# Expert tiles ordered by group, and the final sum spread over the tile loop

### What is the reference?

```python
x = x + attn(cond(x, itok_B_0_7, w1), wq, wk, wv, wp)      # (128, 32, 256)
x = x + ffn(cond2(x, itok_B_1_198, w2), router_w, gate_w, up_w, down_w)

# ffn: B, T, D, F, E, K = (.., .., 256, 96, 16, 2)
probs = softmax(einsum('btd,de->bte', h, router_w))
routing_weights, routing_idx = top_k(probs, K)             # 2 of 16 experts
routing_weights = routing_weights / sum(routing_weights)
g, u = einsum('btd,edf->ebtf', h, gate_w), einsum('btd,edf->ebtf', h, up_w)
expert_out = einsum('ebtf,efd->ebtd', silu(g) * u, down_w)
out = einsum('ebtd,bte->btd', expert_out, combine)
```

### What does the change do?

The tiles' table is made anew. A tile stands in the order of the group of tokens with whose rows it begins, and by expert inside a group. VectorE keeps the fill count of every expert after every group, counts the tiles begun, and finds each tile's expert and first row from one row of 128 cells; two small TensorE operations bring both onto one partition. Most of it is done in the last iterations of the attention stage, and constants for it are made by GpSimd in iteration 3. With this order the tiles numbered below `fin_at(q)` hold all rows of the group of `q`.

The final sum has six buffers in place of sixteen, apart from the weights. In the tile loop ScalarE issues load `q` in step `fin_at(q) + 7` (2 more for odd `q`), once the earlier tiles' scatters have landed; VectorE adds in the steps `+ 11` and `+ 12`; ScalarE issues the store in step `+ 14`. `fin_at` is 23, 31, 39, 47, 55, 63, 71 and 79 for the eight groups. The steps of loads are thus 30, 32, 38, 40 and so on to 78, 80, 86, 88, and the loop of tiles has 82 steps. SyncE's loop over tiles is unrolled.

```diff
+FIN_BUFS = 6
+CELLS = GROUPS * E
+FIN_LOAD = 7
+FIN_ADD = 11
+FIN_STORE = 14
...
+    def all_put(eng, n):
+
+        for j in range(DEEP):
+            eng.wait_ge(y_put[j], 16 * ((n - j + DEEP - 1) // DEEP))
+
+    def begun_by(g):
+
+        return (TOPK * GT * (g + 1) + E * (P - 1)) // P
+
+    def fin_at(q):
+
+        return begun_by(q * TF // TG)
...
-            for j in range(DEEP):
-                sp.wait_ge(y_put[j], 16 * ((EXPERT_TILES - j + DEEP - 1) // DEEP))
-
-            for q in range(FIN):
-                sp.dma_start(fin[q], y_v[:, q * TF:(q + 1) * TF, :, :]).then_inc(fin_in[q], 16)
...
-            for q in range(FIN):
+            def load_fin(q):
+
+                all_put(act, fin_at(q))
+                if q >= FIN_BUFS:
+                    act.wait_ge(fin_ok, q - FIN_BUFS + 1)
+                act.dma_start(fin[q % FIN_BUFS], y_v[:, q * TF:(q + 1) * TF, :, :]).then_inc(fin_in[q], 16)
+
+            def store_out(q):
+
                 act.wait_ge(fin_ok, q + 1)
                 act.dma_start(out_v[:, q * TF:(q + 1) * TF, :], X[:, q * TF:(q + 1) * TF, :]).then_inc(out_put, 16)
+
+            for k in range(EXPERT_TILES + FIN_STORE + 2 * TG // TF):
+                if k < EXPERT_TILES + LAG:
+                    step(k, k % DEEP, k // DEEP, None)
+                for q in range(FIN):
+                    if k == fin_at(q) + FIN_LOAD + 2 * (q % (TG // TF)):
+                        load_fin(q)
+                    if k == fin_at(q) + FIN_STORE + 2 * (q % (TG // TF)):
+                        store_out(q)
...
+            for k in range(EXPERT_TILES + FIN_ADD + 2 * TG // TF):
+                if k < EXPERT_TILES + LAG:
+                    step(k, k % DEEP, k // DEEP, None)
+                for q in range(FIN):
+                    at = fin_at(q) + FIN_ADD + 2 * (q % (TG // TF))
+                    if k == at:
+                        add_first(q)
+                    if k == at + 1:
+                        add_second(q)
...
+            def count_tiles(g0, g1):
+
+                n = g1 - g0
+                new, old = begun[:, g0 + 1:g1 + 1, :], begun[:, g0:g1, :]
+                v.scalar_tensor_tensor(out=new, in0=filled[:, g0 + 1:g1 + 1, :], scalar=1.0 / P, in1=up[:, :].unsqueeze(1).to_broadcast([P, n, E]), op0=ALU.mult, op1=ALU.add)
...
+                for i, step_ in enumerate((1, 2, 4)):
+                    v.tensor_tensor(cum[(i + 1) % 2][:, g0:g1, E // 2:], cum[i % 2][:, g0:g1, E // 2:], cum[i % 2][:, g0:g1, E // 2 - step_:E // 2 + E - step_], ALU.add)
+                    dve.drain()
...
+                if it == GROUPS:
+                    prepare_tables()
...
+                if it == GROUPS + 1:
+                    count_tiles(0, GROUPS - 1)
...
+            place_pads()
+            count_tiles(GROUPS - 1, GROUPS)
+            make_tables()
...
+            t_.transpose(ps_pt[0:1, 0:P], my_row[:, :], ident[:, :]).then_inc(row_ready, 1)
...
+            t_.matmul(ps_o[0:1, 0:WORDS], my_expert[:, :], word_of[:, :], start=True, stop=True).then_inc(words_ready, 1)
```

More of the change, by code:

```diff
@@ L151, in build_in @@
     den = sb("den", [P, TG])
-    filled = sb("filled", [P, E])
+    filled = sb("filled", [P, GROUPS + 1, E])
     pos = sb("pos", [P, TG, E])
@@ L163, in build_in @@
     FIN_WORDS = TF * TOPK * D
-    fin = [arena[:, i * FIN_WORDS:(i + 1) * FIN_WORDS].rearrange("p (t k d) -> p t k d", t=TF, k=TOPK) for i in range(FIN)]
+    fin = [arena[:, PAD_AT + i * FIN_WORDS:PAD_AT + (i + 1) * FIN_WORDS].rearrange("p (t k d) -> p t k d", t=TF, k=TOPK) for i in range(FIN_BUFS)]
     xe = [hrow[:, 0, i // TOPK, i % TOPK, :] for i in range(DEEP)]
@@ L176, in build_in @@
     sel = sb("sel", [P, E])
-    cnt = sb("cnt", [P, E])
-    cum = [sb(f"cum{i}", [P, E // 2 + E]) for i in range(2)]
     tile_no = sb("tile_no", [P, EXPERT_TILES])
     live = sb("live", [P, EXPERT_TILES])
[L181 to L188, removed]
+    part_no = sb("part_no", [P, 1])
+    up = sb("up", [P, E])
+    begun = sb("begun", [P, GROUPS + 1, E])
+    cum = [sb(f"cum{i}", [P, GROUPS, E // 2 + E]) for i in range(2)]
+    ends = sb("ends", [P, GROUPS, E])
+    row_jump = sb("row_jump", [P, GROUPS, E])
+    expert_jump = sb("expert_jump", [P, GROUPS, E])
+    jump = sb("jump", [P, GROUPS, E])
+    past = sb("past", [P, CELLS])
+    passed_by = [sb(f"passed_by{i}", [P, CELLS]) for i in range(2)]
+    my_no = sb("my_no", [P, 1])
+    my_row = sb("my_row", [P, 1])
+    my_expert = sb("my_expert", [P, 1])
+    place_of = sb("place_of", [P, WORDS, PACK])
+    word_of = sb("word_of", [P, WORDS])
+    first_row = sb("first_row", [1, EXPERT_TILES], i32)
+    expert_of = sb("expert_of", [1, WORDS], i32)
     bank = [ctx.enter_context(nc.psum_tensor(f"bank{i}", [P, 512], fp32)) for i in range(8)]
@@ L213, in build_in @@
     scattered = [sem(f"scattered{i}") for i in range(2)]
-    gu_in, dw_in, pad_ok, padi_ok, padded, first_row_ok, expert_ok = [
-        sem(n) for n in ("gu_in", "dw_in", "pad_ok", "padi_ok", "padded", "first_row_ok", "expert_ok")]
+    gu_in, dw_in, pad_ok, padi_ok, padded, table_ok, my_row_ok, my_expert_ok, row_ready, words_ready, first_row_ok, expert_ok = [
+        sem(n) for n in ("gu_in", "dw_in", "pad_ok", "padi_ok", "padded", "table_ok", "my_row_ok", "my_expert_ok", "row_ready", "words_ready", "first_row_ok", "expert_ok")]
     xe_in = [sem(f"xe_in{i}") for i in range(DEEP)]
@@ L243, in since @@
         eng.wait_ge(s, k - ago + first)
-    def tiles(eng, step, begin=None):
-        for i in range(2):
-            got = begin(i) if begin else None
-            for j in range(DEEP):
[L250 to L257, removed]
     def put_before(eng, j, i, ago):
@@ L263, in put_before @@
             eng.wait_ge(y_put[(j - ago) % DEEP], 16 * turn)
-    def registers(eng, name, n, i):
-        turn = i if isinstance(i, int) else "n"
-        return [eng.alloc_register(f"{name}{m}_{turn}") for m in range(n)]
+    def all_put(eng, n):
[5 more added lines that the diff above has]
+        return begun_by(q * TF // TG)
     out_v = out.rearrange("(t b) s d -> (b s) t d", b=BT)
@@ L393, in first_rows, with load_row @@
             def first_rows(i):
[L394 to L401, removed]
+                n = min(DEEP, EXPERT_TILES - DEEP * i)
+                rows = [sp.alloc_register(f"row{m}_{i}") for m in range(n)]
+                sp.load(rows, first_row[0:1, DEEP * i:DEEP * i + n])
                 return [sp.snap(r, donate=True, min_val=0, max_val=E * PITCH - P) for r in rows]
-            def load_rows(k, j, i, row):
-                if isinstance(k, int) and k >= EXPERT_TILES:
-                    return
+            def load_row(k, row):
                 since(sp, hh_ok, k, DEEP)
-                sp.dma_start(xe[j], routed[bass.ds(row[j], P), :]).then_inc(xe_in[j], 16)
-            tiles(sp, load_rows, first_rows)
-            for j in range(DEEP):
-                sp.wait_ge(y_put[j], 16 * ((EXPERT_TILES - j + DEEP - 1) // DEEP))
-            for q in range(FIN):
-                sp.dma_start(fin[q], y_v[:, q * TF:(q + 1) * TF, :, :]).then_inc(fin_in[q], 16)
+                sp.dma_start(xe[k % DEEP], routed[bass.ds(row, P), :]).then_inc(xe_in[k % DEEP], 16)
+            rows = first_rows(0)
+            for i_ in range(2):
+                sp.wait_ge(scattered[i_], 16 * TOPK * TILES // 2)
+            sp.wait_ge(padded, 16)
+            for k in range(EXPERT_TILES):
+                if k and k % DEEP == 0:
+                    rows = first_rows(k // DEEP)
+                load_row(k, rows[k % DEEP])
             sp.wait_ge(out_put, 16 * (TILES // TF))
@@ L454, in _ @@
             g_.iota(pad_at[:, 0:1], [[0, 1]], base=0, channel_multiplier=PADS, allow_small_or_imprecise_dtypes=True)
-            g_.iota(tile_no[:, :], [[1, EXPERT_TILES]], base=0, channel_multiplier=0, allow_small_or_imprecise_dtypes=True)
-            g_.memset(cum[0][:, :], 0.0)
-            g_.memset(cum[1][:, :], 0.0)
             g_.memset(eighth[:, :], 1.0)
-            g_.memset(ek_all[:, :, :], 0.0)
-            for i in range(PACK):
-                g_.memset(place_of[:, i:i + 1], float(E ** i))
             g_.iota(expert_no[:, :], [[1, E]], base=0, channel_multiplier=0, allow_small_or_imprecise_dtypes=True)
-            g_.iota(filled[:, :], [[PITCH, E]], base=0, channel_multiplier=0, allow_small_or_imprecise_dtypes=True)
+            g_.iota(filled[:, 0, :], [[PITCH, E]], base=0, channel_multiplier=0, allow_small_or_imprecise_dtypes=True)
             for i in range(2):
@@ L470, in _, with table_constants @@
             g_.affine_select(out=eighth[:, :], in_=eighth[:, :], compare_op=ALU.is_ge, fill=0.0, base=P // E - 1, pattern=[[P // E, E]], channel_multiplier=-1)
+            def table_constants():
+                g_.iota(tile_no[:, :], [[1, EXPERT_TILES]], base=0, channel_multiplier=0, allow_small_or_imprecise_dtypes=True)
+                g_.iota(part_no[:, :], [[0, 1]], base=0, channel_multiplier=1, allow_small_or_imprecise_dtypes=True)
```

(117 more changed lines are left out.)

### What did one profiled run look like?

One profiled execution on the slowest core, in us unless ns is written; L12 is line 12 of the kernel. 1 busy time (PEld: TensorE's weight loads), 2 busy tenths in 40 slices (PEclk: granted clock), 3 DMA queues, 4 the chain that ended last, 5 costly groups with the idle time before them and its releaser, 6 DMA issues.

```text
span 412.5 us, 10274 instructions
## 1 busy us (share of the span) xinstructions
PE 310.9 (75%) x3266; PEld 233.1 (57%) x3281; DVE 257.2 (62%) x880; ACT 250.7 (61%) x589; POOL 212.1 (51%) x258
## 2 busy tenths in 40 slices
PE   3866998989898989989674601999999999991000
PEld 1433555758575666757453500998999899880000
DVE  2654386899999999897874382344444444440865
ACT  9263678787888979788765600466666666660000
POOL 7263324234574747576537662266776676673000
PEclk9699899999999999999995755799999999996555
DMA  6625465635556472636666867466666666523999
GB/s 204 192 83 129 99 127 117 135 74 120 134 160 131 116 185 52 175 82 184 154 167 177 224 213 246 114 180 173 178 187 185 175 171 192 161 61 106 370 399 348
DMA packets 76900, 68.89 MB, mean 167 GB/s; under 512 B 41002, under 2 KB 65967, under 8 KB 76720
## 3 DMA queue, kind: packets, MB, share of 16 engines
q1 hardware_dynamic: 65008, 43.76, 43.5%
q0 software_dynamic: 7296, 20.02, 13.2%
q10 hardware_dynamic: 4544, 4.46, 3.2%
HBM read 35.36 MB, written 30.62 MB: 160 GB/s over the span
## 4 chain that ended last, share of the span: by engine, by line
PE 22%; issue 21%; DVE 16%; POOL 14%; DMA 10%; ACT 8%; SPq 4%; DVEq 3%; POOLq 1%; ACTq 1%
POOL y_d L555 11%; SPq L416 4%; DMA arena<-y_d 4%; PE bank L1267 3%; PE bank L1303 3%; PE bank L1239 2%; PE bank L1150 2%; PE bank L1252 2%; PE bank L1173 2%; POOL routed L516 2%; PE bank L1188 2%; DMA qT<-in_L_cond_weights,ids 2%; ACT cen L592 1%; ACT cen L601 1%; DVE amax L839 1%
## 5 line engine op out<-in xcount | busy, mean ns | idle before, releaser
L555 POOL DMA_INDIRECT y_d<-cen,di x79 | 77.6, 983 | 47.5 <-issue 33.4
L516 POOL DMA_INDIRECT routed<-hrow,posi x64 | 64.3, 1005 | 18.8 <-issue 16.8
L1095 DVE SCALAR_TENSOR_TENSOR kT<-kT,hrow,bank 128x96 f32<-128x96 f32 x79 | 24.8, 314 | 71.2 <-ACT kT L775 71.2
L1409 PE MATMUL bank<-arena,qT 128*128 x316 | 66.6, 334 | 0.1
L497 POOL TENSOR_TENSOR sc<-sc,mx 128x512 f32<-128x512 f32 x28 | 29.4, 1050 | 43.5 <-DVE mx L900 43.3
L1409 PEld LDWEIGHTS bank<-arena,qT 128*128 128x128 f32 x316 | 51.1, 195 | 0.5 <-issue 0.5
L1419 PE MATMUL bank<-arena,sc 96*128 x158 | 47.3, 381 | 0.0
L1403 PE MATMUL bank<-ident,hrow 128*128 128x128 f32 x158 | 31.3, 281 | 18.8 <-DMA hrow<-routed 18.8
L780 ACT ACTIVATE cen<-bank 128x256 f32<-128x256 f32 x79 | 30.3, 383 | 23.6 <-PE bank L1419 23.4
L770 ACT ACTIVATE qT<-bank 128x256 f32<-128x256 f32 x79 | 30.0, 379 | 19.7 <-PE bank L1403 19.7
L1403 PEld LDWEIGHTS bank<-ident,hrow 128*128 128x128 f32 x158 | 22.6, 145 | 27.1 <-DMA hrow<-routed 19.2
(11 more groups left out here) (178 smaller groups left out, 690.3 us busy)
## 6 DMA issues: line engine op xcount, KB each, us to landing
hrow<-routed SPq DMA_DIRECT2D x79, 129.0 KB, 2.5
arena<-y_d SPq DMA_DIRECT2D x16, 512.0 KB, 12.4
v_d<-v_sb SPq DMA_DIRECT2D x8, 544.0 KB, 3.9
vx<-v_d SPq DMA_DIRECT2D x32, 136.0 KB, 3.4
X<-in_x SPq DMA_DIRECT2D x8, 512.0 KB, 4.0
out_x<-X ACTq DMA_DIRECT2D x16, 256.0 KB, 8.8
arena<-kT SPq DMA_DIRECT2D x60, 64.0 KB
arena<-in_L_ffn_gate_w SPq DMA_DIRECT2D x4, 384.0 KB
```

The source lines that it names most:

```text
L516: g_.indirect_dma_start(routed, bass.IndirectOffsetOnAxis(ap=posi[g % 2][:, t, k:k + 1], axis=0), hrow[:, g % 2, t, k, :], None).then_inc( ...
L555: g_.indirect_dma_start(y_d, bass.IndirectOffsetOnAxis(ap=di[:, n:n + 1], axis=0), ye[n], None, bounds_check=Y_ROWS - 1, oob_is_err=False) ...
L1095: v.scalar_tensor_tensor(out=hh[n % 2], in0=sg[n % 2], scalar=xe[n][:, D + 1:D + 2], in1=bank[2 + n % 2][:, F:2 * F], op0=ALU.mult, op1=AL ...
L1409: last = t_.matmul(bank[2 + n][:, 0:2 * F], xeT[n][:, c, :], gu[:, c, bass.ds(expert(k - 1), 1), :].rearrange("p o f -> p (o f)"), start=( ...
```

### How fast was the old version?

| | |
|---|---|
| median time of 3 runs | 415.44 us (412.89 to 419.49) |
| the profiled execution's own time | 414.24 us |
| its span | 412.5 us |
| TensorE busy | 310.9 us (75%) |
| VectorE busy | 257.2 us (62%) |
| ScalarE busy | 250.7 us (61%) |
| GpSimd busy | 212.1 us (51%) |
| mean DMA rate | 167 GB/s |

### What did the forecast say?

The prediction took the DMA engines to bound the final stage, about 35 us, and TensorE to be busy throughout the tile loop. Its terms: 415.4 - 25 + 3 + 2 + 1 = 396 us, with 388 to 406 us 8 times in 10.

### Did it help?

New time over old: 0.9503, so faster.

The changed kernel takes 394.62 us (median of 10 runs, 391.94 to 398.67), the kernel before 415.1 us in the same comparison (10 runs, 411.92 to 419.49). The ratio is 0.9503, with a 95% interval of 0.9466 to 0.954: faster by 5.0%. The span of the profiled execution, whose own time is 391.52 us, is 389.7 us, where 412.5 us stood. That execution was the fastest of the changed kernel, some 3 us under its median, so its parts add up to a little more than the gain of the medians (22.8 us against 20.5 us).

The account below looks back on a forecast made before the run.

Parts of the forecast that it names:

- The stretch behind the tiles: After the last expert tile: two load issues, a landing, two sums and a store, 10 us where 35 us stood.
- The store's 3 us: After the last expert tile: the final store takes about 3 us of the 10 us that stay there.
- 3 for full DMA engines: In the expert tile loop: 27 us of moved transfers just fit 28 us of idle DMA share, with 3 us of stretch.
- 2 for issues and sums: In the expert tile loop: added ScalarE issues and VectorE sums cause bubbles that busy TensorE can't make good, 2 us.
- the moved transfers fit into the idle share: Under the expert tiles: 27 us of moved full-share transfers just fit into 28 us of idle share over 70 us.
- The constants and the counting of tiles: In the attention stage, ahead of the first tile: making constants and counting tiles costs 1 us.
- The strongest way to the other side: In the tile loop: late loads stall VectorE and ScalarE 52 us, TensorE idle; 420 us or more; chance of slower 0.04.

### Why was the prediction right?

The prediction said 396 us (388 to 406); 394.62 us was measured, and 398.38 us for the same kernel in a second comparison.

**The main cause.** Before the change the final sum ran alone behind the last expert tile: 37.9 us between the issue of the last scatter and the end, at a DMA share of 1.0 from 380 us on, with nothing else to do. The change issues fourteen of the sixteen loads (thirteen of them have landed by then) and twelve of the sixteen stores before the last scatter, under the tiles, where TensorE set a pace of 1.4 us for each tile and the DMA engines moved 178 GB/s in 300 to 340 us. The stretch behind the last scatter shrank to 12.5 us, by 25.4 us; the prediction had 25. With the sum alone put back behind the tiles, new order and tables kept, the kernel took 415.35 us against 415.18 us of the kernel before: the overlap is the whole gain, within 2 us either way.

**The stretch behind the tiles was said to be 10 us in place of 35.** It was 12.5 in place of 37.9, counted from the issue of the last scatter. The prediction started its count at the first load that is left and left out, on both sides, that the last scatter has to land: the second-last load goes out 2.4 us after that scatter's issue. From that load on it took 10.1 us. The difference is untouched by it. The store's 3 us in those 10 us were an estimate without a row behind it; 2.5 us passed from the issue of the last store to the end.

**The loop was said to grow by 5 us**, 3 for full DMA engines and 2 for issues and sums. It grew by 3.5 us in one profile and 4.2 us in the other (118.5 us to 122.0 and 122.7). That the total came near was partly luck, for the split into two separate costs was not how it works. In the changed kernel the steps in which VectorE waits for a late load, with the steps right behind them, are 3.4 us longer in all than the 1.42 us of an undisturbed step, and the twelve steps in which ScalarE issues a load only 0.5 us. With sums and stores two steps later, and the DMA share still at 0.93 and 0.89, the loop took 119.4 us; with sums of 4 columns, 119.6 us, although VectorE still waited 4.6 us for loads. So it needs both at once: a load that lands after the four steps it has (5.7 us; the longest landing was 7.0 us), and a sum of 0.69 us behind it in the same step. Then TensorE, which has no slack, stands: 0.81 us in the first profile, up to 1.4 us in the second. Without either, about 1 us of growth is left. With loads of 16 KB the loop took 120.2 us and had no such wait, but there ScalarE took 0.53 us and not 0.39 us to issue each, and the steps with these issues were 2.2 us longer in all.

**That the moved transfers fit into the idle share** (27 us of transfers at a DMA share of 1.0 into 28 us of idle share) was borne out. The windows of the whole loop, before and then changed (stretch, length, busy us of PE, PEld, DVE, ACT, POOL, granted clock, DMA share, GB/s):

```profile
256.10:374.60 118.50, 116.04 (x711) 103.27 (x711) 50.17 (x237) 72.27 (x237) 76.66 (x78) 0.97 0.58 158
255.20:377.20 122.00, 118.08 (x711) 103.19 (x711) 66.02 (x262) 73.34 (x237) 77.64 (x78) 0.98 0.78 238
```

Length times share gives 69 and 95 us of full-share work, 26 us more, at a cost of 3.5 us of loop. That it *just* fits is not shown. With each of the thirteen loads made twice, the loop grew by a further 19.0 us and the kernel took 415.57 us, no more than 0.7% below the kernel before. But some 8 us of the 19.0 go with ScalarE's second issue in a step: the thirteen steps with two issues were 8.7 us longer in all, and how much of the rest is a limit of the DMA engines stays open.

**The constants and the counting of tiles, ahead of the first tile, were said to cost 1 us.** This term isn't settled. The changed kernel's first tile starts at 255.2 us in one profile and at 259.3 us in another, against 256.1 us in the only profile of before. Six of the seven profiles of kernels with the new tables start the first tile 1.5 to 4.4 us later than before (257.6 to 260.5 us), so it may cost more than 1 us. The kernel with the sum put back, which has the same tables, was as fast as the kernel before, within about 2 us either way.

**The strongest way to the other side**, VectorE standing 2 us for each load and ScalarE as long for the scatters, with TensorE behind them, was real, and small here: in 300 to 372 us VectorE had five waits, 5.2 us in all, and ScalarE eight for scatters, 3.2 us in all. The kernel with doubled loads shows larger ones: landings of up to 10.2 us, waits of up to 4.4 us, and the gain gone.

The Trainium skill, "DMA: Bandwidth & Descriptors", section "Issuing engines are not separate DMA queues", says that transfers started by different engines run on the same 16 DMA engines and interleave. The trace agrees: with ScalarE's loads and stores under the tiles, SyncE's loads of tile rows (129 KB) landed in 4.1 and 4.9 us at the median in the two profiles of the changed kernel (3.0 to 3.3 us in the variants with whole loads), against 2.5 us before, 2.7 us with the sum put back, and 2.4 us when ScalarE's loads were cut to 16 KB.

### What carries over to other kernels?

Most of a last phase that only moves data can be gained (here 25 of 38 us) if an earlier loop is paced by something else and its transfers leave room. Compare the moved work, in full-share us, with the idle share of that loop, and look for the order of the work that lets pieces finish early. Then give each hidden transfer more steps to land than its longest landing under load, and keep the work that follows it out of the step that may already be late. Count the issues as work of the engine that makes them: one of 0.39 us in a step cost next to nothing here, two in one step cost 0.7 us on average. A test that adds transfers adds issues too, so it doesn't measure the DMA engines alone.

### What was not expected of the hardware?

- In 300 to 340 us the DMA engines moved 287 to 293 GB/s in every kernel with whole loads in the tile loop, whether they were made once or twice, at a share of 0.88 to 0.93, while the final sum alone reached 369 to 384 GB/s at a share of 1.00 to 1.04. It was no ceiling: with doubled loads 325 GB/s were moved in 370 to 382 us, at 0.93. A like share thus stood beside different rates, by what was moved.
- ScalarE took longer to issue a load of 16 KB in pieces of 16 columns (0.53 us) than one of 512 KB (0.39 us).
- With sums of 4 columns VectorE could stand 4.6 us in six waits and TensorE stood 0.2 us for it.
- The start of the first tile moved by 5.3 us (255.2 to 260.5 us) between executions of kernels that are the same up to there, more than the terms of the loop that were in question. So parts of a span should be compared between profiles, not the ends.
